# A new order on VectorE in a graph layer's neighbour pipeline, and one-hots moved from GpSimd to ScalarE

## The edit

In the neighbour pipeline `add` is split in three, and VectorE's order for one turn of the loop changes. The second choice's row one-hots, relu(1 - |row - j|), were a GpSimd subtraction over half of the tiles, then ScalarE's Abs and Relu over the same half; now ScalarE computes the Abs tile by tile straight from the iota, with the tile's row number as its bias, and then the Relu over the half. The token buffers of the expert stage move to a part of `xs` that is free earlier, and GpSimd clears them ahead of the barrier, once the stores of x have landed.

```diff
+        low_second = carve([NT])
-        distance = xs_flat[:, ROWS + NT * MOE_TILES:...].bitcast(F16).rearrange("p (t j) -> p t j", t=NT)
+        TG_AT = ROWS + NT * MOE_TILES + 8
+        tg = xs_flat[:, TG_AT:TG_AT + RING * XW].rearrange("p (u d) -> p u d", d=XW)
...
                 pool.iota(iota_h[:, :], [[1, P]], ...).then_inc(s_z, 1)
-                pool.wait_ge(s_z, 1)
                 pool.wait_ge(s_x1s, 16 * NT)
-                pool.wait_ge(s_hf, 1)
-                for a, b in HALVES:
-                    each = [P, b - a, P]
-                    pool.tensor_tensor(distance[:, a:b, :], half_h[:, 0, 1, a:b].unsqueeze(2).to_broadcast(each),
-                                       iota_h[:, :].unsqueeze(1).to_broadcast(each), ALU.subtract).then_inc(s_ds, 1)
+                pool.memset(tg[:, :, :], 0.0).then_inc(s_tok0, 1)
...
+                act.wait_ge(s_z, 1)
+                act.wait_ge(s_x1s, 16 * NT)
+                act.wait_ge(s_hf, 1)
                 for h, (a, b) in enumerate(HALVES):
-                    act.wait_ge(s_ds, h + 1)
-                    act.activation(distance[:, a:b, :], distance[:, a:b, :], ACT.Abs).then_inc(s_da, 1)
+                    for n in range(a, b):
+                        last = act.activation(oh_row[:, 1, n, :], iota_h[:, :], ACT.Abs, scale=-1.0,
+                                              bias=low_second[:, n:n + 1])
+                    last.then_inc(s_da, 1)
                     act.wait_ge(s_da, h + 1)
-                    act.activation(oh_row[:, 1, a:b, :], distance[:, a:b, :], ACT.Relu, scale=-1.0,
+                    act.activation(oh_row[:, 1, a:b, :], oh_row[:, 1, a:b, :], ACT.Relu, scale=-1.0,
                                    bias=ones[:, 0:1]).then_inc(s_or, 1)
...
                 def add(n):
                     dve.wait_ge(s_ny, n + 1)
                     dve.tensor_tensor(xs[:, n, 0:D], xs[:, n, 0:D], ps[:, 4 + n % 2, 0:D], ALU.add).then_inc(s_x1, 1)
+
+                def statistics2(n):
                     dve.wait_ge(s_x1, n + 1)
                     dve.bn_stats(st2[:, n, :], xs[:, n, 0:D]).then_inc(s_nst, 1)
+
+                def join2(n):
                     dve.wait_ge(s_nst, n + 1)
                     dve.bn_aggr(mean_var2[:, n, :], st2[:, n, :]).then_inc(s_var2, 1)
                 for n in range(NT + 1):
+                    if n < NT:
+                        add(n)
                     if n:
                         invert(n - 1)
+                    if n < NT:
+                        statistics2(n)
+                    if n:
                         norm(n - 1)
                     if n < NT:
-                        add(n)
+                        join2(n)
...
+                dve.tensor_copy(low_second, half_i[:, 0, 1])
                 dve.tensor_copy(half_h, half_i).then_inc(s_hf, 1)
...
-        tg = over_x(RING, XW)
...
-                pool.memset(tg[:, :, :], 0.0).then_inc(s_tok0, 1)
                 pool.wait_ge(s_tok0, 1)
```

More of the change, by code:

```diff
@@ L624, in gnn_moe @@
         s_hf, s_or = sem("slot_halves_ready"), sem("second_row_one_hots_ready")
-        s_ds, s_da = sem("row_distances_ready"), sem("row_distances_absolute")
+        s_da, s_tok0 = sem("row_distances_ready"), sem("token_buffers_cleared")
         s_z, s_oq, s_qd = sem("queue_constants_ready"), sem("queue_one_hots_ready"), sem("queues_complete")
@@ L637, in gnn_moe @@
         oh_row = xs_flat[:, 0:ROWS].bitcast(F16).rearrange("p (c t j) -> p c t j", c=2, t=NT)
-        distance = xs_flat[:, ROWS + NT * MOE_TILES:ROWS + NT * MOE_TILES + ROWS // 2].bitcast(F16)\
-            .rearrange("p (t j) -> p t j", t=NT)
+        TG_AT = ROWS + NT * MOE_TILES + 8
+        tg = xs_flat[:, TG_AT:TG_AT + RING * XW].rearrange("p (u d) -> p u d", d=XW)
         oh_col = xs_flat[:, ROWS:ROWS + NT * MOE_TILES].bitcast(F16).rearrange("p (c t j) -> p c t j", c=2, t=NT)
@@ L1387, in _ @@
                 last.then_inc(s_qd, 1)
-        s_xg, s_tok0 = sems("tokens_gathered", RING), sem("token_buffers_cleared")
+        s_xg = sems("tokens_gathered", RING)
         s_xp, s_xh, s_xe = sem("tokens_transposed"), sem("tokensT_high"), sem("tokensT_ready")
@@ L1421, in gnn_moe @@
         yw = over_x(2, D)
-        assert at_xs[0] <= (NT + 1) * XW
+        assert at_xs[0] <= TG_AT and TG_AT + RING * XW <= (NT + 1) * XW
         XP, HP, GP, YP = (0, 7), 1, 3, 5
```

## The computation

```python
# graph layer, on feat = layernorm(x)
h = relu(feat @ W_pool.T + b_pool)
m = h[src] * weight
neigh = segment_max(m, dst, num_segments=n)        # 0 for a node without edges
x = x + feat @ W_self.T + b_self + (neigh @ W_neigh.T + b_neigh)
# experts, on xf = layernorm(x)
gate_logits = xf @ Wg + bg
top_w, top_i = top_k(gate_logits, 2)
top_w = softmax(top_w)
for e in range(8):
    out = out + w_dense[:, e:e + 1] * (gelu(xf @ W1[e] + b1[e]) @ W2[e] + b2[e])
x = x + out
```

## Baseline

| | |
|---|---|
| time, median of 3 runs | 1095.39 us |
| profiled execution: its time, its span | 1096.04 us, 1094.3 us |
| busy in the span: TensorE, VectorE, ScalarE, GpSimd | 715.3, 712.8, 485.9, 635.9 us |
| TensorE busy, 640 to 660 us (neighbour pipeline), granted clock | 18.71 of 20 us, 1.00 |
| VectorE busy, 640 to 660 us | 15.37 of 20 us |
| mean of one, 628 to 684 us: add, statistics, norm | 417, 427, 417 ns |
| mean of one there: join of statistics, reciprocal | 182, 164 ns |
| granted clock, 690 to 720 us (routing) | 0.50 |
| clearing of the token buffers behind the barrier: start, length, next gather | 717.20, 0.98, 718.44 us |
| large bias load (4096 KB): issue, time to landing | 704.05 us, 14.9 us |

### Its profile

One profiled execution on the slowest core, in us unless ns is written; L12 is line 12 of the kernel. 1 busy time (PEld: TensorE's weight loads), 2 busy tenths in 40 slices (PEclk: granted clock), 3 DMA queues, 4 the chain that ended last, 5 costly groups with the idle time before them and its releaser, 6 DMA issues. The chain is left out here.

```text
span 1094.3 us, 19286 instructions
## 1 busy us (share of the span) xinstructions
PE 715.3 (65%) x4059; PEld 470.1 (43%) x4060; DVE 712.8 (65%) x2013; ACT 485.9 (44%) x1030; POOL 635.9 (58%) x588
## 2 busy tenths in 40 slices
PE   4833434343543435567666198159999999999995
PEld 3522222121221213233333176137777777777773
DVE  4766858696796969776666467945555555555553
ACT  2424434363443535554544244224554554555552
POOL 6767777676776767777777452224344344334332
PEclk9955555555555555555555589579999999999998
DMA  8867787786867868766666376742222222222210
GB/s 252 291 217 228 229 273 229 283 285 211 299 218 277 283 201 284 265 219 224 213 224 225 135 242 216 259 155 44 38 33 42 42 37 44 44 39 44 38 15 1
DMA packets 80130, 188.68 MB, mean 172 GB/s; under 512 B 14316, under 2 KB 44899, under 8 KB 77759
## 3 DMA queue, kind: packets, MB, share of 16 engines
q1 hardware_dynamic: 45772, 114.00, 28.8%
q0 software_dynamic: 32400, 71.75, 25.7%
q10 hardware_dynamic: 1890, 2.27, 0.7%
HBM read 105.30 MB, written 84.57 MB: 174 GB/s over the span
## 5 line engine op out<-in xcount | busy, mean ns | idle before, releaser
L771 POOL DMA_INDIRECT arena<-h_rows,arena x383 | 410.9, 1073 | 137.4 <-issue 84.0
L1052 DVE SCALAR_TENSOR_TENSOR arena<-arena 128x256 f32<-128x256 f32 x416 | 198.5, 477 | 127.5 <-ACT arena L860 90.0
L860 ACT ACTIVATE arena<-arena 128x256 f32<-128x256 f32 x416 | 189.8, 500 | 119.3 <-DMA arena<-h_rows,arena 108.9
L1434 POOL DMA_INDIRECT xs<-ffn_in,q_tok x56 | 58.3, 1041 | 189.0 <-ACT xs L1517 187.8
L1611 PE MATMUL ps<-arena,xs 128*128 x1344 | 156.1, 273 | 2.2 <-DVE xs L1549 2.2
L1587 PE MATMUL ps<-arena,xs 128*128 x672 | 155.6, 382 | 0.9 <-DVE xs L1530 0.9
L1611 PEld LDWEIGHTS ps<-arena,xs 128*128 128x128 f16 x1344 | 130.0, 98 | 31.9 <-issue 7.3
L1549 DVE SCALAR_TENSOR_TENSOR xs<-ps,sh,xs 128x512 f16<-128x512 f32 x112 | 78.9, 746 | 86.8 <-ACT xs L1510 86.8
L1501 ACT ACTIVATE xs<-xs 128x512 f32<-128x512 f32 x112 | 70.5, 630 | 101.6 <-DVE xs L1540 100.0
L1063 DVE TENSOR_SCALAR arena<-arena 128x128 bf16<-128x128 bf16 x416 | 110.6, 266 | 0.0
L1441 POOL DMA_INDIRECT out_dram<-xs,q_tok x56 | 88.1, 1573 | 32.9 <-ACT xs L1517 17.0
(11 more groups left out here) (253 smaller groups left out, 1059.1 us busy)
## 6 DMA issues: line engine op xcount, KB each, us to landing
running_max<-arena SPq DMA_DIRECT2D x104, 512.0 KB, 3.7
arena<-in_L_ffn_W_dram SPq DMA_DIRECT2D x16, 1024.0 KB, 6.6
w_parts<-arena SPq DMA_DIRECT2D x8, 1024.0 KB, 10.3
arena<-h_rows,arena POOLq DMA_INDIRECT x383, 3.7
arena<-w_parts SPq DMA_DIRECT2D x5, 1024.0 KB, 6.9
arena<-in_L_ffn_b_dram SPq DMA_DIRECT2D x1, 4096.0 KB, 14.9
early_columns<-arena SPq DMA_DIRECT2D x4, 896.0 KB, 4.8
ffn_in<-arena SPq DMA_DIRECT2D x1, 3300.0 KB, 12.1
```

The source lines that it names most:

```text
L771: pool.indirect_dma_start(gath[:, s, :], None, h_dram, bass.IndirectOffsetOnAxis(idxg[:, k, s:s + 1], 0), bounds_check=last_h, oob_is_err= ...
L860: act.activation(run[:, k, s, :], gath[:, s, :], ACT.Copy, scale=col(w_e, g * G + s)).then_inc(s_scaled, 1)
L1052: dve.scalar_tensor_tensor(out=run[:, k, s, :], in0=before, scalar=col(flag, g * G + s), in1=run[:, k, s, :], op0=ALU.add, op1=ALU.max).th ...
```

## Forecast, written ahead of the run

The prediction took a tight TensorE-VectorE exchange, one tile every 2.04 us, to bound the kernel where the change acts. 1095.4 + 30 (pipeline) - 5 (routing tail) = 1120, plus 2 us for first tiles: 1122 us, range 1112 to 1143.

## On the chip

The kernel now needs 2.3% more time.

The changed kernel takes 1120.77 us, the median of four runs (1115.06 to 1123.09), against 1095.52 us for the kernel before, now over four runs too (1093.16 to 1095.93): a ratio of 1.0229, 95% interval 1.0203 to 1.0255. It is 25 us slower.

The account below looks back on a forecast made before the run.

Parts of the forecast that it names:

- The wait on TensorE: Neighbour pipeline, between product and transpose: add, reciprocal, statistics and norm nearly in series, about 1.4 us where the gap was 0.19 us.
- The period: Time per tile in the neighbour pipeline: from 2.04 us to about 3.3 us, over 24 periods 30 us more.
- ScalarE's square root: Neighbour pipeline: hiding it behind the add, where it idles VectorE 0.36 us per tile, gains nothing, since TensorE waits for VectorE.
- The clock: Neighbour pipeline: if the granted clock stays at 0.5 for part of it, the time goes towards 1145 us.
- slow first tiles: Neighbour pipeline: first tiles at the half clock, 2 us more.
- The routing tail: Routing behind the pipeline gets shorter: net 5 us less.
- The terms on the engines: Routing: VectorE's first half ends about 5 us sooner; ScalarE's 25 small operations, 0.25 us each, and two Relus keep pace.
- what the first gathers give back: End of routing: the first gathers now run beside the large bias load and may give back 1 us.
- GpSimd beside VectorE: Routing: VectorE's column one-hots took 6.94 us beside GpSimd's 7.76 us subtraction; the same work without it 1.73 us.

## Review

### Why the prediction was right

Forecast was 1122 us, between 1112 and 1143, with slower at 91%. Measured were 1120.77 us, and 1095.52 us for the kernel before. The main cause is VectorE's new order: it waits for the product of tile n before it normalizes tile n-1, while TensorE, whose order was left alone, needs the norm of tile n-1 right behind that same product. The two engines then take turns instead of overlapping. TensorE idles 1.29 us per tile where it idled 0.19 us or less, and a tile takes 3.21 us instead of 2.05 us. In the kernel before, the new order by itself cost 28.9 us (1123.62 against 1094.71 us); with the old order put back into the changed kernel it took 1092.44 us; and with the new order kept but TensorE's transpose moved back by one tile, 1086.89 us.

- **The wait on TensorE.** Forecast was about 1.4 us, the length of add, reciprocal, statistics and norm in series; measured were 1.29 us. Independent operations on VectorE start before the one ahead has ended (statistics at 656.52, norm at 656.87, 0.35 us apart though the first takes 0.43 us), which the sum allowed for too little.
- **The period.** This wait and 1.92 us of TensorE's own work, 3.3 us, was the forecast; measured were 3.21 us. Over the pipeline the forecast was 30 us, the traces show 27.3 us: 25.5 us between first and last add, and 1.8 us behind the last add (5.5 instead of 3.8 us to the logits), where one more norm is still to do and the clock is down.
- **ScalarE's square root.** The forecast was that hiding it behind the add gains nothing, and in this kernel it gained nothing. VectorE's old wait of 0.36 us before the reciprocal is gone, and in its place stands a wait of 1.92 us before the add. When TensorE's transpose was moved back by one tile, with VectorE's new order kept, the period fell to 1.80 us and the kernel to 1086.89 us. So the new order costs nothing once the consumer of the norm moves with it. How much it then earns is not shown, as the later transpose was not run with the old order.
- **The clock.** A part of the range was for a granted clock of 0.5 with TensorE idle 40% of a tile, and 2 us were set for slow first tiles. Neither came: the clock was 1.00 from 628 to 700 us, with TensorE busy for 59% of that time, and the first two adds were 1.4 us apart. It fell to 0.50 only in the last tiles, around 702 us. The Trainium skill, "TensorE: Matmul & The Clock Gate", section "HAM oscillation — how this bites in real kernels", describes long waits for a DMA between groups of matmuls, which throttle the clock again and again. The waits here are short ones for VectorE, and the trace shows no such throttling at 1.29 us each.
- **The routing tail.** Forecast were 5 us less; measured were 3.2 us in the traces and 2.3 us in the medians (1092.44 us with the old order put back against 1094.71 us, a ratio whose 95% interval just reaches 1.0). The terms on the engines were as forecast or better: VectorE's column one-hots took 1.62 instead of 6.94 us once GpSimd no longer worked beside them, ScalarE's 25 one-hot operations, 0.39 us long each, started 0.30 us apart (0.25 us each forecast) and kept pace, and from the logits to the issue of the first gather it was 27.7 us instead of 33.5 us. The term that was mis-sized is what the first gathers give back: 1 us forecast, 3.7 us measured, the first gather landing 6.6 us after its issue instead of 2.9 us (1.1 us of it came back, since the second one had then landed too: 1.8 instead of 2.9 us from the first transpose to the first product). With only an eighth of the bias load that runs beside the gathers (expert 0's biases, the others left out) the landing was 2.9 us again and the kernel 3.6 us faster.
- **GpSimd beside VectorE.** The prediction took VectorE's slow operations beside GpSimd for contention, and the changed trace bears it out: without GpSimd the two take 1.62 us. In the trace before, GpSimd's two subtractions take 4.22 us from 697.53 and 3.57 us from 701.73. VectorE's two, which start behind them at 699.07 and 702.40, take 3.40 and 3.61 us, where one takes 0.85 us without GpSimd. VectorE's operation that started ahead of GpSimd, at 697.39, took 1.76 us, the same as in the changed trace. The Trainium skill, "SBUF — State Buffer", section "SBUF: two separate sides", says that the two engines share a port pair under an exclusive lock, whose loser blocks for the whole instruction. The trace agrees: each of VectorE's two ends 0.7 us behind the end of the GpSimd operation that ran when it started.

The errors partly cancelled: 3 us too much for the pipeline and 2 us for a slow clock, against 2 us too much gain in the tail and 0.8 us that the expert stage took longer. That the median came within 1.3 us of the forecast is in part luck; that it came out 25 us slower is not.

### What to carry to other kernels

Before an engine's order in a pipeline is changed, write down for each engine what stands behind what in its list: a loop turns serial as soon as A's next order needs a result that B may only start after A's present one. VectorE's idle 0.36 us looked like the thing to hide, and hiding it put 1.1 us more of waiting on TensorE. Moving the consumer of the norm back by one tile turned the changed kernel's 25 us of loss into 8 us of gain. And when work ahead of a DMA is shortened, look at what the DMA queues are doing at the new, earlier time: of 5.8 us gained ahead of the gathers, 3.7 us were lost behind a 4 MB load, and only 1.1 us of these came back.

### What the runs showed of the hardware

- Four indirect gathers of GpSimd's queue, issued over 4 us into a 4 MB load of SyncE's queue, landed together within 0.9 us of each other, just after the load. None of their packets moved in the first 4 us behind the first issue; with an eighth of that load they began to move 1.6 us behind it. The Trainium skill, "DMA: Bandwidth & Descriptors", section "Queues, rings and completion order", says that a DMA engine takes turns between queues packet by packet; by that alone a gather might have got through earlier. Here none landed before the load, and why is open.
- The full clock (2.4 GHz, granted 1.00) held through 72 us of a loop in which TensorE idled 1.29 us in every 3.21 us.
- A GpSimd operation that reads SBUF held back VectorE operations with two inputs there that started behind it: they took 3.40 and 3.61 us instead of 0.85 us.
